# The mask of the first attention moved from TensorE to VectorE, the row maximum handed to the exponential as its bias

## The diff under test

In the first attention the mask is no longer put into PSUM by two matmuls ahead of each group of scores. VectorE scales the scores, adds the mask and writes them to SBUF in one instruction, and then takes the negated maximum from SBUF; the subtraction of the maximum is dropped, and ScalarE's exponential gets the negated maximum as its bias, as in the second attention. GpSimd makes the high half of the next weight piece too, where ScalarE made it. The lists of all four engines are put in another order, and TensorE's list is unrolled for three pairs ahead of its loop instead of one.

```diff
+    def high_on_pool(self, pool, q, pair):
+        self.wait_in(pool, q)
+        pool.tensor_copy(self.piece(pair[0], q), self.raw[q.p0 % 2][:]).then_inc(self.high_done, 1)
...
+    SCALE = HD ** -0.5 if twin else w["exp_scale"][0:S, 0:1]
...
                 if not (p.first and d == 0):
-                    pe.wait_ge(sub_done if twin else masked_done, p.val(DUOS, d))
-                for e in range(2 if twin else 0):
-                    pe.matmul(psS[0:S, 4 * e:4 * e + 4, 0:S], identb[0:S, 0:S], mask[0:S], start=True, stop=False,
-                              skip_group_check=True)
+                    pe.wait_ge(masked_done, p.val(DUOS, d))
...
-            run_slots(pe, slot)
+            run_slots(pe, slot, head=3 if twin else 1)
...
-                act.wait_ge(sub_done if twin else max_done, p.val(DUOS, d + 1))
+                act.wait_ge(max_done, p.val(DUOS, d + 1))
                 for n in range(8):
                     x, total = E[d][0:S, n, :], rsum[d][0:S, n:n + 1]
-                    if twin:
-                        m = act.activation(x, x, ACT.Exp, scale=SCALE, accum_out=total)
-                    else:
-                        m = act.activation(x, x, ACT.Exp, bias=rmax[d][0:S, n:n + 1], accum_out=total)
+                    m = act.activation(x, x, ACT.Exp, bias=rmax[d][0:S, n:n + 1], accum_out=total)
...
             def slot16(p):
                 copy_out(p, "oT", 0)
                 copy_out(p, "v", 0)
+                pT_copy(p, 2, back=True)
                 copy_out(p, "oT", 1)
-                pT_copy(p, 2, back=True)
-                next_high(p)
                 copy_out(p, "xT", 0)
                 exps(p, 0)
+                copy_out(p, "oT", 2)
                 pT_copy(p, 3, back=True)
                 exps(p, 1)
                 copy_out(p, "qk", 0)
-                copy_out(p, "oT", 2)
+                copy_out(p, "oT", 3)
+                exps(p, 2)
+                pT_copy(p, 0)
                 copy_out(p, "qk", 1)
-                exps(p, 2)
-                copy_out(p, "oT", 3)
                 copy_out(p, "qk", 2)
-                pT_copy(p, 0)
                 copy_out(p, "qk", 3)
                 exps(p, 3)
                 pT_copy(p, 1)
...
+            def slot16(p):
+                if not (p.last or ended(p)):
+                    norm.root(pool, p.shift(1))
+                scale_rows(p, 3, back=True)
+                gathered(p)
+                gather(p, 0)
+                scale_rows(p, 0)
+                if late and not ended(p):
+                    split.high_on_pool(pool, p, late["split"])
+                scale_rows(p, 1)
+                gather(p, 1)
+                scale_rows(p, 2)
+                if late and not ended(p):
+                    split.low(pool, p, late["split"])
...
             def largest(p, d):
                 if ended(p):
                     return
-                if twin:
-                    dve.wait_ge(scores_done, p.val(DUOS, d + 1))
-                    dve.tensor_reduce(rmax[d % 2][0:S, :], psS[0:S, :, 0:S], AX.X, ALU.max).then_inc(max_done, 1)
-                else:
-                    dve.wait_ge(masked_done, p.val(DUOS, d + 1))
-                    dve.tensor_reduce(rmax[d][0:S, :], E[d][0:S], AX.X, ALU.max, negate=True).then_inc(max_done, 1)
+                dve.wait_ge(masked_done, p.val(DUOS, d + 1))
+                dve.tensor_reduce(rmax[d][0:S, :], E[d][0:S], AX.X, ALU.max, negate=True).then_inc(max_done, 1)
 
             def mask_scores(p, d):
                 if ended(p):
                     return
                 dve.wait_ge(scores_done, p.val(DUOS, d + 1))
-                dve.scalar_tensor_tensor(E[d][0:S], psS[0:S, :, 0:S], w["exp_scale"][0:S, 0:1],
+                dve.scalar_tensor_tensor(E[d][0:S], psS[0:S, :, 0:S], SCALE,
                                          mask[0:S, 0:1, :].to_broadcast([S, 8, S]), ALU.mult, ALU.add).then_inc(masked_done, 1)
-
-            def subtract(p, d):
-                if ended(p):
-                    return
-                dve.wait_ge(max_done, p.val(DUOS, d + 1))
-                dve.tensor_tensor(E[d][0:S], psS[0:S, :, 0:S], rmax[d % 2][0:S, :].unsqueeze(2).to_broadcast([S, 8, S]),
-                                  ALU.subtract).then_inc(sub_done, 1)
```

More of the change, by code:

```diff
@@ L366, in attention @@
 def attention(nc, name, H, c, w, HD, sb, psum, sem, final=None, late=None, room=None, words=None, landed=()):
-    ident, identb, mask = c["ident"], c["identb"], c["mask"]
+    ident, mask = c["ident"], c["mask"]
     twin = HD == 16
@@ L379, in attention @@
     BLOCKS = 8 // GROUPS
-    SCALE = float(HD) ** -0.5
     NBANK = 4
+    SCALE = HD ** -0.5 if twin else w["exp_scale"][0:S, 0:1]
     norm = Norm(name, c, H, sb, sem)
@@ L393, in attention @@
         E = [room[:, k * 8 * S:(k + 1) * 8 * S].rearrange("p (h k) -> p h k", h=8) for k in range(DUOS)]
-    rmax = [sb(name + f"rmax{k}", [P, 8], F32) for k in range(2 if twin else DUOS)]
+    rmax = [sb(name + f"rmax{k}", [P, 8], F32) for k in range(DUOS)]
     rsum = [sb(name + f"rsum{k}", [P, 8], F32) for k in range(DUOS)]
@@ L407, in attention @@
     xn_done = sem(name + "xn_done")
-    scores_done, max_done, sub_done, exp_done = (sem(name + n) for n in ("scores_done", "max_done", "sub_done", "exp_done"))
-    masked_done = None if twin else sem(name + "masked_done")
+    scores_done, masked_done, max_done, exp_done = (sem(name + n) for n in ("scores_done", "masked_done", "max_done", "exp_done"))
     inv_done, scaled, turned, pT_done = (sem(name + n) for n in ("inv_done", "scaled", "turned", "pT_done"))
@@ L422, in attention @@
     if twin:
-        ORDER = [("oT", 0), ("v", 0), ("oT", 1), ("xT", 0), ("proj", 0), ("oT", 2), ("qk", 0), ("qk", 1), ("qk", 2), ("oT", 3),
-                 ("qk", 3), ("proj", 1)]
+        ORDER = [("oT", 0), ("v", 0), ("oT", 1), ("xT", 0), ("oT", 2), ("proj", 0), ("qk", 0), ("oT", 3),
+                 ("qk", 1), ("qk", 2), ("qk", 3), ("proj", 1)]
         BACK = [("oT", 0), ("oT", 1), ("oT", 2), ("oT", 3), ("proj", 0), ("proj", 1)]
@@ L508, in scores @@
                 if d == 0:
-                    wait_copied(pe, (before(p), ("qk", QK_USES - 1) if p.first or not twin else ("proj", 1)))
+                    wait_copied(pe, (before(p), ("qk", QK_USES - 1)))
                 if not (p.first and d == 0):
-                    pe.wait_ge(sub_done if twin else masked_done, p.val(DUOS, d))
-                for e in range(2 if twin else 0):
-                    pe.matmul(psS[0:S, 4 * e:4 * e + 4, 0:S], identb[0:S, 0:S], mask[0:S], start=True, stop=False,
-                              skip_group_check=True)
+                    pe.wait_ge(masked_done, p.val(DUOS, d))
                 high, low = qkT[p.p0 % 2]
@@ L521, in scores @@
                             m = pe.matmul(psS[0:S, 4 * e + i, 0:S], a[row:row + ROW, tile, s], b[row:row + ROW, QT + tile, s],
-                                          start=(n == 0 and not twin),
-                                          stop=(n == len(passes) - 1 and (i == 3 or not twin)), skip_group_check=True)
+                                          start=(n == 0), stop=(n == len(passes) - 1), skip_group_check=True)
                 m.then_inc(scores_done, 1)
@@ L613, in slot16 @@
                 shared(p, "v", 0)
+                turn(p, 2, back=True)
                 shared(p, "oT", 1)
-                turn(p, 2, back=True)
                 scores(p, 1)
                 shared(p, "xT", 0)
+                turn(p, 3, back=True)
+                shared(p, "oT", 2)
+                scores(p, 2)
                 shared(p, "proj", 0)
-                shared(p, "oT", 2)
-                turn(p, 3, back=True)
-                scores(p, 2)
                 shared(p, "qk", 0)
+                shared(p, "oT", 3)
+                scores(p, 3)
                 shared(p, "qk", 1)
+                turn(p, 0)
                 shared(p, "qk", 2)
-                scores(p, 3)
-                shared(p, "oT", 3)
-                turn(p, 0)
                 shared(p, "qk", 3)
+                turn(p, 1)
                 shared(p, "proj", 1)
-                turn(p, 1)
             def slot64(p):
@@ L713, in exps @@
                     return
-                act.wait_ge(sub_done if twin else max_done, p.val(DUOS, d + 1))
+                act.wait_ge(max_done, p.val(DUOS, d + 1))
                 for n in range(8):
                     x, total = E[d][0:S, n, :], rsum[d][0:S, n:n + 1]
-                    if twin:
-                        m = act.activation(x, x, ACT.Exp, scale=SCALE, accum_out=total)
-                    else:
-                        m = act.activation(x, x, ACT.Exp, bias=rmax[d][0:S, n:n + 1], accum_out=total)
+                    m = act.activation(x, x, ACT.Exp, bias=rmax[d][0:S, n:n + 1], accum_out=total)
                 m.then_inc(exp_done, 1)
-            def next_high(p):
-                if not ended(p):
-                    split.high(act, p, late["split"])
```

(32 more changed lines are left out.)

## What the kernel has to compute

```python
def _L0_attn_ref(hidden_states, w_attn, b_attn, w_proj, b_proj):
    ...
    qkv = hidden_states @ w_attn.T + b_attn
    q, k, v = jnp.split(qkv, 3, axis=-1)
    ...
    w = jnp.einsum('bhnd,bhmd->bhnm', q, k) * jax.lax.rsqrt(float(D))
    mask = jnp.tril(jnp.ones((S, S), dtype=jnp.float32))
    w = jnp.where(mask > 0, w, NEG)
    w = jax.nn.softmax(w, axis=-1)
    attn = jnp.einsum('bhnm,bhmd->bhnd', w, v)
    attn = attn.transpose(0, 2, 1, 3).reshape(B, S, E)
    return attn @ w_proj.T + b_proj
```

## The kernel as it stood

| | |
|---|---|
| time, two runs | 1454.25 us (1454.18 to 1454.32) |
| profiled execution | 1452.09 us, its span 1450.1 us |
| TensorE busy | 1349.7 us, 93% of the span |
| VectorE busy | 1075.8 us, 74% |
| ScalarE busy | 980.6 us, 68% |
| GpSimd busy | 471.7 us, 33% |

### Profiler output for the unedited kernel

The page is one execution under the profiler, slowest core; times in us unless marked ns, Lnnn a source line. Parts: engine busy times, 40 slices in busy tenths (PEclk is TensorE's granted clock), DMA queues, the critical chain, the costliest instruction groups (busy, mean ns, idle before and its releaser), DMA issues. The chain is left out here.

```text
span 1450.1 us, 40446 instructions
## 1 busy us (share of the span) xinstructions
PE 1349.7 (93%) x14425; PEld 1159.6 (80%) x14434; DVE 1075.8 (74%) x2356; ACT 980.6 (68%) x3470; POOL 471.7 (33%) x534
## 2 busy tenths in 40 slices
PE   7799999999489999999998999999999999987887
PEld 6588888887389999999997788888888888875754
DVE  2588888887477777777774577777777777774988
ACT  2499999998347544444445587777777777782965
POOL 4255565444212121212120123222222322223955
PEclk9899999999799999999999999999999999997999
DMA  9101111000200000000000000000000000000002
GB/s 242 50 28 37 38 38 38 29 29 1 79 9 16 7 14 8 14 7 14 7 7 1 2 2 1 0 0 0 0 0 0 0 0 0 0 2 1 0 20 84
DMA packets 17997, 29.93 MB, mean 21 GB/s; under 512 B 3832, under 2 KB 8664, under 8 KB 17816
## 3 DMA queue, kind: packets, MB, share of 16 engines
q1 hardware_dynamic: 15544, 26.13, 6.1%
q0 software_dynamic: 1536, 2.53, 0.6%
q10 hardware_dynamic: 864, 0.59, 0.2%
HBM read 24.27 MB, written 3.74 MB: 19 GB/s over the span
## 5 line engine op out<-in xcount | busy, mean ns | idle before, releaser
L1219 ACT ACTIVATE f_silu<-f_psD 128x228 f32<-128x228 f32 x256 | 92.1, 360 | 176.7 <-PE f_psD L277 175.1
L720 ACT ACTIVATE a_E<-a_E,a_rmax 114x114 f32<-114x114 f32 x512 | 191.9, 382 | 22.9 <-DVE a_rmax L836 22.9
L1349 DVE TENSOR_TENSOR f_hid<-f_silu,f_psW 128x228 f32<-128x228 f32 x256 | 99.6, 389 | 85.4 <-ACT f_silu L1219 68.4
L793 POOL TENSOR_TENSOR a_E<-a_E,a_rinv 114x912 f32<-114x912 f32 x64 | 111.2, 1738 | 143.5 <-DVE a_rinv L857 143.5
L877 DVE TENSOR_TENSOR a_qkT_low<-a_psM,a_qkT_high 128x456 f16<-128x456 f32 (+1 forms) x192 | 119.4, 623 | 38.3 <-ACT a_qkT_high L683 26.6
L793 POOL TENSOR_TENSOR f_x<-f_x,a_rinv 114x912 f32<-114x912 f32 x64 | 108.7, 1709 | 118.4 <-DVE a_rinv L857 118.4
L275 PE MATMUL a_psM<-a_xT_high,a_late_high 128*128 128x228 f16 x512 | 136.1, 266 | 9.3 <-DVE a_qkT_low L877 7.3
L683 ACT ACTIVATE a_qkT_high<-a_psM 128x456 f16<-128x456 f32 (+1 forms) x160 | 87.1, 545 | 84.9 <-PE a_psM L277 78.6
L718 ACT ACTIVATE f_x<-f_x 114x114 f32<-114x114 f32 x512 | 144.0, 288 | 0.0
L275 PE MATMUL f_psU<-f_late_high,f_hid_high 128*114 128x256 bf16 x512 | 142.2, 278 | 1.0 <-DVE H L1369 0.2
L277 PE MATMUL f_psU<-f_late_high,f_hid_low 128*114 128x256 bf16 x512 | 139.8, 273 | 0.0
(11 more groups left out here) (257 smaller groups left out, 4308.3 us busy)
## 6 DMA issues: line engine op xcount, KB each, us to landing
a_next_piece<-f_late_dram SPq DMA_DIRECT2D x16, 256.0 KB, 2.7
a_after_piece<-a_late_dram SPq DMA_DIRECT2D x16, 256.0 KB, 2.9
f_next_piece<-a_late_dram SPq DMA_DIRECT2D x16, 256.0 KB, 2.7
out_dram<-H SPq DMA_DIRECT2D x32, 114.0 KB
f_x<-patches_dram SPq DMA_DIRECT2D x9, 384.0 KB, 11.9
raw_a_qk<-a_qk_dram SPq DMA_DIRECT2D x1, 1024.0 KB, 15.5
tok_W<-tok_W_dram SPq DMA_DIRECT2D x2, 384.0 KB, 4.1
f_x<-f_gate_dram SPq DMA_DIRECT2D x1, 768.0 KB, 4.6
```

Of the source, the lines that this page charges most:

```text
L720: m = act.activation(x, x, ACT.Exp, bias=rmax[d][0:S, n:n + 1], accum_out=total)
L793: pool.tensor_tensor(E[d][0:S], E[d][0:S], rinv[d][0:S, :].unsqueeze(2).to_broadcast([S, 8, S]), ALU.mult).then_inc(scaled, 1)
L1219: act.activation(act_s[j % 2][:].rearrange("p s k -> p (s k)"), psD[j % 2][:, 0:PAIR], ACT.Silu).then_inc(silu_done, 1)
L1349: dve.tensor_tensor(hid[j % 2][:].rearrange("p s k -> p (s k)"), act_s[k][:].rearrange("p s k -> p (s k)"), psW[k][:, 0:PAIR], ALU.mult).t ...
```

## Forecast, written ahead of the run

ScalarE was to become the first attention's bound: 17.43 + 3.0 - 0.6 = 19.8 us per pair against 19.10, plus 0.3 us of surviving wait, so 1.0 us times 16 pairs, 16 us: 1470 us, range 1460 to 1483 us.

## Measured

New time over old: 1.0143, so slower.

The changed kernel takes 1475.05 us (two runs, 1474.29 to 1475.80) against 1454.25 us: a ratio of 1.0143, 95% interval 1.0099 to 1.0187. It is slower, by 20.8 us.

The account below looks back on a forecast made before the run.

Parts of the forecast that it names:

- What bounds the stage: First attention: TensorE sets the pace at 19.10 us per pair; after the change ScalarE becomes the bound at 19.8 us.
- The price of the operand: First attention's exponentials: a bias operand adds 93 ns to each of 32 per pair, 3.0 us in all on ScalarE.
- TensorE's gain: First attention: dropping mask matmuls frees 0.53 us four times per pair, 2.1 us; TensorE's bound falls to about 17.0 us.
- The wait that was left on ScalarE: First attention: ScalarE waits 1.67 us per pair before the change; some 0.3 us of that was expected to stay.
- The sum: First attention: 1.0 us more per pair, times 16 pairs, makes 16 us and a kernel of 1470 us.
- moving the weight piece to GpSimd: First attention: the weight piece leaving ScalarE gives back 0.62 us per pair.

## Afterwards

### Why the prediction was right, and which term was too small

The forecast was 1470 us, within 1460 to 1483; 1475 us was measured.

**What bounds the stage.** The forecast said that TensorE sets the pace of the first attention before the change, that ScalarE is close behind, and that the change hands the bound to ScalarE. That held: before, TensorE shows no idle time and ScalarE waits for it, 1.3 us per pair in front of v; after, that wait is gone and TensorE waits for ScalarE, 15.0 us in eight pairs in front of its transposes. Per pair of sequences ScalarE's busy time went from 17.87 to 19.98 us, against 19.53 us that the pair took before. The main cause of the loss is the bias operand of the exponential: with that operand alone added to the kernel before, holding zeros, the kernel took 1475.55 us, as much as the whole change, and with the operand alone taken out of the changed kernel (the maximum is then left out of the exponential) it took 1430.65 us, 23.6 us under the 1454.25 of before.

**The price of the operand.** The forecast took 93 ns from the second attention's exponentials (381 ns with a bias, 288 ns without in the first) and expected 3.0 us per pair. The two runs show 2.87 and 2.84 us, 90 ns for each exponential. The check inside one stage was worth making: copies of the same shape take 628 ns with a scale read per partition and 548 ns without, so the price belongs to the operand and not to the stage. The Trainium skill states it too: in "ScalarE: Activation LUTs", section "What ACT_TABLE_LOAD costs", each pointer operand of 128 by 1 adds about 93 ns to an activation; the traces here agree, with 90 ns of ScalarE's busy time.

**TensorE's gain.** The forecast put the mask matmuls at 0.53 us per group of scores, 2.1 us per pair, and TensorE's need at about 17.0 us. It started from a window of 19.10 us; the pair was 19.53 us, and so the need is 17.4 us. Without the operand, the changed kernel's pair takes 18.30 us with TensorE busy for 17.49 us. TensorE's work fell as forecast, and that bought nothing while ScalarE needed 19.98 us.

**The wait that was left on ScalarE: the term that was too small.** The forecast let 0.3 us of ScalarE's waits per pair survive; 1.3 us did, in front of the copy of the transposed normalized rows. It was not the old wait for v, which is gone, but a new one made by the new orders: VectorE's reciprocal of the previous pair's last group now stands ahead of the rows, so GpSimd's 1.70 us scaling of that group runs while VectorE writes them, and the two rows take 2.24 us instead of 0.88 us. With GpSimd held back until the rows are written, and nothing else changed, the rows took 475 ns each again, the wait fell to 0.3 us, a pair from 21.27 to 20.25 us, and the kernel took 1464.78 us. The forecast read none of the new orders for what would now run at the same time, although the trace of the kernel before shows in its second attention what it costs: 2.32 us for two rows beside a multiply of 1.71 us.

**The sum.** The bias adds about 2.9 us of ScalarE work per pair; moving the weight piece to GpSimd takes off 0.6 to 0.8 us (the trace has 622 ns for the copy that left; the zero-bias kernel's 20.74 us of ScalarE work against the 19.98 of the changed kernel leaves 0.76). ScalarE's idle time per pair was 1.67 us and is 1.30 us. So 2.11 us more work less 0.37 us of idle time is 1.74 us per pair, 27.8 us in 16 pairs, against 27.1 us in the trace of the stage. The total shows 23.9 us in the two profiled runs since the unchanged rest took 3.2 us less, and 20.8 us in the timed runs.

**What was luck.** The forecast had 2.4 us more work per pair and 1.4 us less idle time, 1.0 us in all, where 2.11 us more work and 0.37 us less idle time were measured. So the work was put 0.3 us too high and the surviving wait 1.0 us too low, and the stage lost 27.1 us where 16 us were forecast. That the total came within 5 us of 1470 us is in part because these two errors partly cancel and because the rest took less. With GpSimd held back, so that the wait was the 0.3 us of the forecast, the kernel took 1464.78 us, 5 us under the forecast.

**What stays open.** Holding GpSimd back gained 13.9 us in the stage and only 10.3 us in the measured time. The code behind the stage took 1072.4 us in the trace of the changed kernel and 1075.6 to 1076.1 us in the four others; seven further runs of the kernel before spread from 1449.52 to 1454.99 us, so that differences of this size occur without any change, but with one trace of each kernel it is not shown that this one is chance. Why TensorE's pair is 18.30 us rather than 17.49 us without the operand was not separated; the same collision with GpSimd is still in that kernel, its rows taking 1150 ns each and ScalarE waiting 0.9 us for them. No run takes out the mask matmuls alone, changes the orders alone, or unrolls TensorE's list alone, so what each of these is worth by itself is not shown; nor was the kernel run without the operand and with GpSimd held back.

### What to carry to other kernels

Before work is moved off the engine that sets the pace, add up what the next engine will have to do for it: here TensorE lost 2.1 us per pair, and one operand on 32 small exponentials gave ScalarE 2.9 us in a stage where it had 1.7 us to spare. A price per instruction weighs most where the instructions are small: here it is 90 ns on an exponential of 288 ns. The subtraction of the maximum that the change dropped took VectorE, which had room, one instruction of 1087 ns per group of scores; the bias that took its place costs ScalarE, which had little, eight times 90 ns. When orders change, look at which VectorE and GpSimd instructions will newly run side by side.

### What the runs showed of the hardware

A VectorE instruction with both tensors in SBUF stood still behind a GpSimd multiply with both tensors in SBUF: two rows of 256 took 2.24 us beside it and 0.88 us without it, and the 1.36 us between is most of the 1.70 us that the multiply took, while the multiply kept its time (1.70 us beside the rows, 1.71 us without them). Only the first of the two rows is long, 1.84 us; the second, written after the multiply had ended, took 0.47 us. The Trainium skill's "SBUF — State Buffer", section "Who interferes with whom", says that a VectorE instruction with two SBUF inputs contends with a GpSimd instruction that reads SBUF, and that the order of issue decides which of the two blocks; the trace agrees, with the GpSimd multiply starting at 162.29 us and the rows, which were held up, at 162.44 us.

GpSimd made the high half of a 128x512 weight piece in 612 ns, as fast as ScalarE did with 622 ns.
